# Four early weight chunks in the slots of the rows by source, and the elementwise softmax steps of two edge kinds on GpSimd

### What does this kernel compute?

```python
h = relu(layernorm(x))                                   # 256 x 1024
feat = concat([h[src], h[dst]], axis=1)                  # 8448 x 2048
e_f = concat([relu(feat[:128] @ W_hh + b_hh), relu(feat[128:768] @ W_oo + b_oo),
              relu(feat[768:] @ W_ho + b_ho)])           # each W is 2048 x 1024
logit = (e_f @ W_a + b_a)[:, 0]
alpha = softmax of logit over the edges with the same dst
z = segment_sum(alpha * h[src], dst)
nf2 = concat([h, z], axis=1)
x = x + concat([relu(nf2[:64] @ W_hn + b_hn), relu(nf2[64:] @ W_on + b_on)])
x = x + relu(layernorm(x)) @ Wd.T + l1_bias              # Wd: edge_weight added at [src, dst]
```

### Which lines change?

The four chunks that lay in `Gq[4:8]` now lie in `Gp[6:10]`, are loaded straight behind the first four ring chunks and the small inputs, and are used as hh chunks 9 to 12, behind the ring's (5 to 8). Gathers by destination wait for no hh chunk any more. GpSimd gathers six tiles by source, then eight by destination, then the other six by source, four of which wait for hh chunks 9 to 12. Four elementwise steps on `L_few` go from VectorE to GpSimd, behind its last gather, and the step with the maximum and the exponentials comes one lot later.

```diff
-PRE = PRE_HEAD + 4
+PRE_MID = list(range(PRE_HEAD + WSLOTS, PRE_HEAD + WSLOTS + 4))
+PRE = PRE_HEAD + len(PRE_MID)
+MID_SLOT = 6
...
+def order_of(q):
+
+    if q < SPLIT:
+        return q
+    return q + PRE_HEAD if q < SPLIT + WSLOTS else q + PRE
...
-    if gone < SPLIT:
-        return gone + 1
-    return gone + PRE + 1 if gone < TOPS else TOPS + PRE + (gone - TOPS) // 2 + 1
+    return order_of(gone) + 1 if gone < TOPS else TOPS + PRE + (gone - TOPS) // 2 + 1
...
-        pre += [Gq[:, WSLOTS + n, :] for n in range(PRE - PRE_HEAD)]
+        pre.update((n, Gp[:, MID_SLOT + i, :]) for i, n in enumerate(PRE_MID))
...
+            for n in PRE_MID:
+                load_early(n)
             for q in range(WSLOTS, TOPS + 2 * LATE_TOP):
...
-                if WSLOTS < q < SPLIT and q % 2 and q // 2 - 2 < PRE_HEAD or SPLIT <= q < SPLIT + PRE - PRE_HEAD:
-                    n = q // 2 - 2 if q < SPLIT else PRE_HEAD + q - SPLIT
-                    if q >= SPLIT:
-                        sp.wait_ge(s_wused, q - WSLOTS + 1)
-                    sp.dma_start(pre[n], weights[(SPLIT + n) * P:(SPLIT + n + 1) * P, :]).then_inc(s_pre[n], 16)
+                if WSLOTS < q < SPLIT and q % 2 and q // 2 - 2 < PRE_HEAD:
+                    load_early(q // 2 - 2)
...
+                elif 0 <= i - MID_SLOT < len(PRE_MID):
+                    pool.wait_ge(s_wused, SPLIT + PRE_MID[i - MID_SLOT] + 1)
...
-                elif i >= WSLOTS:
-                    pool.wait_ge(s_wused, SPLIT + PRE_HEAD + i - WSLOTS + 1)
...
-            for i in range(NP):
+            for i in range(MID_SLOT):
                 p_rows(i)
             for i in range(NQ):
                 q_rows(i)
+            for i in range(MID_SLOT, NP):
+                p_rows(i)
...
+            pool.wait_ge(s_invf, 1)
+            pool.wait_ge(s_Lfew, 2)
+            nc.gpsimd.tensor_tensor(L_few[:, :, :, :], L_few[:, :, :, :], inv_few[:, :, :, :], ALU.mult).then_inc(s_few1, 1)
+            pool.wait_ge(s_few1, 1)
+            nc.gpsimd.tensor_tensor(L_few[:, :, :, :], L_few[:, :, :, :], off_few[:, :, :, :], ALU.add).then_inc(s_Lsum, 1)
+            pool.wait_ge(s_exf, NT)
+            nc.gpsimd.tensor_tensor(L_few[:, :, :, :], L_few[:, :, :, :], few[:, :, :, :], ALU.mult).then_inc(s_few1, 1)
+            pool.wait_ge(s_few1, 2)
+            nc.gpsimd.tensor_tensor(A[:, :, :], L_few[:, 0, :, :], L_few[:, 1, :, :], ALU.add).then_inc(s_fewA, 1)
...
-                if g - LAST_OO == 1:
+                if g - LAST_OO == 2:
                     act.wait_ge(s_ef, 1)
...
-                dve.wait_ge(s_Lfew, 2)
-                chain(nc.vector.tensor_tensor(L_few[:, :, :, :], L_few[:, :, :, :], inv_few[:, :, :, :], ALU.mult))
-                chain(nc.vector.tensor_tensor(L_few[:, :, :, :], L_few[:, :, :, :], off_few[:, :, :, :], ALU.add))
+                dve.wait_ge(s_Lsum, 1)
...
-                if g - LAST_OO == 1:
+                if g - LAST_OO == 2:
                     few_max()
-                elif g - LAST_OO == 2:
-                    few_sums()
...
+                if c == 0:
+                    dve.wait_ge(s_fewA, 1)
...
-                    q = SPLIT + n - PRE
-                    if n < PRE:
+                    if n in pre:
                         pe.wait_ge(s_pre[n], 16)
+                        rows = pre[n]
                     else:
+                        q = SPLIT + n - (PRE_HEAD if n < PRE_MID[0] else PRE)
                         chunk_in(q)
-                    rows = pre[n] if n < PRE else W[:, q % WSLOTS, :]
+                        rows = W[:, q % WSLOTS, :]
```

More of the change, by code:

```diff
@@ L192, in gnn_block @@
         den = sb("den", [P, NT], f32)
-        pre = [pre_f[:, n, :] for n in (1, 2, 0)] + [pre_l[:, n, :] for n in range(2)]
-        pre += [Gq[:, WSLOTS + n, :] for n in range(PRE - PRE_HEAD)]
+        pre = dict(enumerate([pre_f[:, n, :] for n in (1, 2, 0)] + [pre_l[:, n, :] for n in range(2)]))
+        pre.update((n, Gp[:, MID_SLOT + i, :]) for i, n in enumerate(PRE_MID))
         psG = pb("psG", [P, 4, HALF], f32)
@@ L211, in gnn_block @@
         s_w = [sem(f"w_in{i}") for i in range(WSLOTS)]
-        s_pre = [sem(f"early_w_in{n}") for n in range(PRE)]
+        s_pre = {n: sem(f"early_w_in{n}") for n in pre}
         s_hi, s_lo, s_wused = sem("w_high_made"), sem("w_low_made"), sem("w_used")
@@ L232, in gnn_block @@
         s_ef, s_exf = sem("few_exp_in"), sem("few_exp_out")
+        s_invf, s_Lsum, s_few1, s_fewA = (sem("few_inverse_made"), sem("few_logits_made"), sem("few_step"),
+                                          sem("few_weights_made"))
         s_ed, s_ex, s_fall = sem("exp_in"), sem("exp_out"), sem("max_fall_out")
@@ L256, in load @@
             def load(q):
-                row = (q if q < SPLIT else q + PRE) * P
+                row = order_of(q) * P
                 sp.dma_start(W[:, q % WSLOTS, :], weights[row:row + P, :]).then_inc(s_w[q % WSLOTS], 16)
@@ L267, in _, with load_early @@
             sp.dma_start(bar[:, :], b_a.broadcast_to((P, 1))).then_inc(s_small, 16)
+            def load_early(n):
+                sp.dma_start(pre[n], weights[(SPLIT + n) * P:(SPLIT + n + 1) * P, :]).then_inc(s_pre[n], 16)
+            for n in PRE_MID:
+                load_early(n)
             for q in range(WSLOTS, TOPS + 2 * LATE_TOP):
@@ L712, in few_counts @@
                 chain(nc.vector.tensor_scalar(off_few[:, :, :, :], few[:, :, :, :], 0.5, NEG, ALU.is_lt, ALU.mult))
-                chain(nc.vector.tensor_scalar(off_few[:, :, :, :], off_few[:, :, :, :], bar[:, 0:1], None, ALU.add))
+                nc.vector.tensor_scalar(off_few[:, :, :, :], off_few[:, :, :, :], bar[:, 0:1], None, ALU.add
+                                        ).then_inc(s_invf, 1)
             def few_max():
-                dve.wait_ge(s_Lfew, 2)
-                chain(nc.vector.tensor_tensor(L_few[:, :, :, :], L_few[:, :, :, :], inv_few[:, :, :, :], ALU.mult))
-                chain(nc.vector.tensor_tensor(L_few[:, :, :, :], L_few[:, :, :, :], off_few[:, :, :, :], ALU.add))
+                dve.wait_ge(s_Lsum, 1)
                 for c in range(NT):
@@ L723, in few_max @@
                 nc.vector.tensor_scalar(nm[:, 0, :], mx[:, 0, :], -1.0, None, ALU.mult).then_inc(s_ef, 1)
[L725 to L728, removed]
             for n, t in enumerate(EARLY):
```

### Where does the old version spend its time?

One profiled execution on the slowest core, in us unless ns is written; L12 is line 12 of the kernel. 1 busy time (PEld: TensorE's weight loads), 2 busy tenths in 40 slices (PEclk: granted clock), 3 DMA queues, 4 the chain that ended last, 5 costly groups with the idle time before them and its releaser, 6 DMA issues.

```text
span 335.0 us, 4146 instructions
## 1 busy us (share of the span) xinstructions
PE 309.7 (92%) x1363; PEld 197.2 (59%) x1363; DVE 254.5 (76%) x433; ACT 176.7 (53%) x437; POOL 156.4 (47%) x148
## 2 busy tenths in 40 slices
PE   0899899999999999999999999969999988989995
PEld 0687588755667576556666655755753644633533
DVE  4646426457999998997688897599897969996244
ACT  3863333272467662878446557366534737752102
POOL 3210058206777777778546886377776300000000
PEclk9999899999999999999999999969997997999997
DMA  7999979996999999999999999999999999999203
GB/s 274 337 355 415 407 268 373 379 402 223 358 391 413 409 407 410 409 407 412 416 408 410 409 411 410 415 409 410 407 410 410 409 409 405 349 414 409 76 0 125
DMA packets 34425, 122.06 MB, mean 364 GB/s; under 512 B 4058, under 2 KB 4570, under 8 KB 34404
## 3 DMA queue, kind: packets, MB, share of 16 engines
q0 software_dynamic: 19008, 69.21, 52.8%
q1 hardware_dynamic: 14004, 47.34, 36.6%
q10 hardware_dynamic: 1392, 5.24, 3.9%
HBM read 115.49 MB, written 6.29 MB: 364 GB/s over the span
## 4 chain that ended last, share of the span: by engine, by line
DMA 32%; POOL 26%; PE 16%; DVE 11%; issue 9%; ACT 4%; ACTq 0%; DVEq 0%
DMA Gq<-q_ho,ids 24%; POOL Gq L382 14%; POOL Gp L368 13%; PE psG L849 7%; DMA W<-weights 4%; DMA q_ho<-T 3%; DVE Gp L667 2%; PE psG L1062 2%; DVE Gp L671 2%; DVE Wl L620 1%; ACT Wh L412 1%; PE psG L1057 1%; PE psG L1013 1%; PE psW L1051 1%; DMA xs<-x 1%
## 5 line engine op out<-in xcount | busy, mean ns | idle before, releaser
L667 DVE TENSOR_TENSOR Gp<-Gp,Gq 128x1024 f32<-128x1024 f32 x65 | 79.3, 1221 | 26.0 <-DMA Gq<-q_ho,ids 23.6
L382 POOL DMA_INDIRECT Gq<-q_ho,ids x60 | 69.3, 1155 | 48.5 <-DVE Gp L667 19.1
L368 POOL DMA_INDIRECT Gp<-p_ho,ids x60 | 68.4, 1140 | 46.5 <-DMA p_ho<-T 26.0
L991 PE MATMUL psG<-W,hT 128*128 128x512 f32 x192 | 85.8, 597 | 0.0
L671 DVE SCALAR_TENSOR_TENSOR Gp<-Gp,wa 128x1024 f32<-128x1024 f32 x65 | 79.1, 1217 | 0.3
L477 ACT ACTIVATE RW<-ohs,ewh 128x256 fp32r<-128x256 f32 x66 | 33.2, 504 | 57.4 <-DVE ohs L658 53.1
L991 PEld LDWEIGHTS psG<-W,hT 128*128 128x128 f32 x192 | 35.7, 192 | 39.7 <-issue 39.4
L899 PE MATMUL psW<-RW,ohd 128*128 128x256 f32 x264 | 44.9, 293 | 0.2
L899 PE MATMUL psA<-RL,ohd 128*128 128x256 f32 x240 | 37.9, 304 | 4.7 <-ACT RL L487 4.1
L899 PEld LDWEIGHTS psW<-RW,ohd 128*128 128x128 f32 x264 | 36.6, 191 | 3.5 <-issue 2.9
L899 PEld LDWEIGHTS psA<-RL,ohd 128*128 128x128 f32 x240 | 32.6, 202 | 10.1 <-ACT RL L487 9.4
(11 more groups left out here) (174 smaller groups left out, 360.2 us busy)
## 6 DMA issues: line engine op xcount, KB each, us to landing
W<-weights SPq DMA_DIRECT2D x63, 512.0 KB, 7.4
Gp<-weights SPq DMA_DIRECT2D x8, 512.0 KB, 9.6
Gq<-weights SPq DMA_DIRECT2D x4, 512.0 KB, 12.3
pre_f<-weights SPq DMA_DIRECT2D x3, 512.0 KB, 9.5
xs<-x SPq DMA_DIRECT2D x2, 512.0 KB, 3.7
h_rows<-h ACTq DMA_DIRECT2D x1, 1024.0 KB, 4.8
pre_l<-weights SPq DMA_DIRECT2D x2, 512.0 KB, 7.3
p_ho<-T ACTq DMA_DIRECT2D x2, 512.0 KB, 5.9
```

The costliest lines, as they stand in the source:

```text
L368: nc.gpsimd.indirect_dma_start(out=Gp[:, i % NP, :], out_offset=None, in_=p_oo if t <= OO_TILES else p_ho, in_offset=bass.IndirectOffsetOn ...
L382: nc.gpsimd.indirect_dma_start(out=Gq[:, i % NQ, :], out_offset=None, in_=q_oo if t <= OO_TILES else q_ho, in_offset=bass.IndirectOffsetOn ...
L667: nc.vector.tensor_tensor(Gp[:, i % NP, :], Gp[:, i % NP, :], Gq[:, i % NQ, :], ALU.add).then_inc(s_sum, 1)
L991: last = nc.tensor.matmul(psG[:, 2 * t + half, :], hT[:, k, t * P:(t + 1) * P], W[:, s, half * HALF:(half + 1) * HALF], start=u != 1 and k ...
```

### How long did it take before?

| what | before |
|---|---|
| time, median of 3 runs | 337.88 us |
| profiled execution, its own time | 336.81 us |
| its span | 335.0 us |
| PE busy | 309.7 us (92%) |
| DVE busy | 254.5 us (76%) |
| ACT busy | 176.7 us (53%) |
| POOL busy | 156.4 us (47%) |
| DMA | 122.06 MB, mean 364 GB/s |
| granted TensorE clock, mean | 0.969 |

### What happened to the run time?

New time over old: 1.0364, so slower.

The changed kernel took 350.19 us (median of 10 runs, 349.09 to 351.63), against 338.5 us for the kernel before beside it: a ratio of 1.0364, 95% interval 1.033 to 1.0399. It is slower by about 12 us. The forecast was 339.6 us with a range up to 344.5.

What follows compares the result with a forecast made beforehand. The prediction took DMA to bound the kernel, with VectorE's last tiles behind it. It summed +5.5 us of transfer debt and -3.5 us at the end to +2 us, giving 339.6 us, range 333.5 to 344.5.

Steps and rivals of the forecast that it cites:

- The head: At the kernel's start: four 512 KB chunks loaded ahead of the ring's fifth chunk, first table expected 2 to 4 us later.
- the wait for hh chunks 9 to 12: Middle: four gathers by source and GpSimd's later issues wait for PE to use these chunks, chunk 9 at 89.5 us; no term.
- the six gathers held back: Around the q_ho store: six row gathers by source move behind those by destination, 3.1 MB, 7.7 us at 409 GB/s.
- a faster store of q_ho: Beside the first gathers by source: storing q_ho should take about 6 us instead of 11.
- a ring that turns earlier: From 72 us: the ring turns from chunk 5 on, letting that stretch and the next carry more bytes.
- 1.6 MB more: Stretch from 72 us and the one behind it: about 1.6 MB more carried, 4 us given back.
- a debt of 4 to 7 us: Transfers left unmoved after the held-back gathers and what comes back: 4 to 7 us, entered in the sum as +5.5 us.
- 3.5 us gained at the end: VectorE's last tiles: four elementwise steps of 4.24 us leave for GpSimd, less perhaps 1 us of contention; entered as -3.5 us.
- The way to the other side: Debt made good before the last tiles, the end's 4.2 us counting in full: 333.7 us; chance of faster 0.32.

### Why was the prediction wrong?

**Main cause.** The change made the kernel 12 us slower because it left the DMA queues short of work between 64 and 112 us, in a kernel that otherwise runs them at about 410 GB/s to the last tiles. By 112 us 5.4 MB fewer had been moved, 13.1 us at 410 GB/s, and the profiled span grew by 13.4 us. Four gathers by source waited for TensorE to use hh chunks 9 to 12, the four weight chunks that now lay in their slots; GpSimd, which issues all gathers in program order, stood 11.34 us before the first of them. And six gathers by source no longer filled the queues while q_ho was made. It was shown by taking the causes away. When the four gathers no longer had to wait for these chunks (TensorE took other rows in their place, so that its hh logits are not the reference's), the kernel took 339.91 us in place of 350.19. When besides that all twelve gathers by source left ahead of those by destination, it took 336.73 us, ratio 0.9969 to the kernel before.

**What bounds the kernel.** The prediction said that DMA does, and that bytes not moved early are never made good. That held: in seven kernels (the changed one and six with a part of the change undone, moved or made alone) the debt, the bytes not moved by 112 us counted at 410 GB/s, gave the change of the span to within 1.2 us.

**The head.** The prediction expected the first table 2 to 4 us later from the four early loads. The first gather by source left 3.6 us later (48.12 against 44.54 us). By itself that costs nothing here: with the loads at the head but the gathers unhindered the kernel was not slower than before. It costs where the gathers hang on TensorE's chunk 9, because that moves as well: with the four loads moved to a later time, much as before the change, and the wait left in, the kernel took 346.15 us, some 4 us less.

**The step that failed: the wait for hh chunks 9 to 12, named and put at nothing.** The prediction counted the six gathers held back as 7.7 us and gave 4 us back for a faster store of q_ho and a ring that turns earlier ("can carry about 1.6 MB more (4 us)"); the difference, 3.7 us, became a debt of 4 to 7 us. That four gathers, and all that GpSimd issues next, wait for TensorE was said, with chunk 9 used at 89.5 us, but no term of the sum stood for it. With this wait taken away the debt measured 4.4 us, with it 13.1: the missing term is 8.7 us of debt, and 9 to 10 us of time. The eight gathers by destination were all issued within 10 us (73.4 to 83.1), and then GpSimd stood for 11.34 us, until 94.41 us. Chunk 9 came some 5 us later than the 89.5 us taken from before, as TensorE began the hh chunks 4.6 us later (71.5 against 66.9 us). Everything behind in GpSimd's program stood too: the ninth gather by destination left at 108.0 us in place of 88.6.

**The term with the wrong sign: 1.6 MB more.** The store of q_ho was indeed faster (a median of 2.7 us to landing in place of 10.1), and from 80 to 88 us the kernel moved 366 GB/s in place of 302. But from 72 to 112 us as a whole it moved (207 + 366 + 235 + 196 + 278) x 8 us = 10.3 MB, against (277 + 302 + 384 + 415 + 410) x 8 us = 14.3 MB: 4.0 MB less, not 1.6 MB more. The ring turned 6 us earlier (83.56 us in place of 89.51) and then stood from 90.45 to 104.56 us, because chunks 9 to 12 do not lie in it: seven loads in these 40 us, as many as before. Even without the wait they carried 353 GB/s, 14.1 MB, and no more than before. That the debt without the wait still came out in the forecast's 4 to 7 us was luck: from 64 to 72 us only 1.8 MB were missing there (152 GB/s in place of 383), not the 3.1 MB of six gathers, and that offset the 1.6 MB that did not come.

**The term that was mis-sized: 3.5 us gained at the end.** Four elementwise steps of 4.24 us were to leave VectorE's path, "less perhaps 1 us of contention" (that gives 3.24 us; the sum took 3.5). Made alone on the kernel before, this half of the change gave a ratio of 1.0027 (0.9994 to 1.006), no gain; putting the steps back in the changed kernel gave 350.11 us in place of 350.19. In the trace VectorE's instructions beside GpSimd's took 7.3 us longer: two one-hots of 0.34 us took 2.44 and 2.52, each ending some 0.15 us behind the GpSimd step beside it. The Trainium skill, page SBUF — State Buffer, section Who interferes with whom, states that the two engines share one pair of ports, which is locked for one of them: a VectorE instruction in a two-port mode and a GpSimd instruction shut each other out for the whole instruction, the one that comes second waiting, and a VectorE instruction with two inputs in SBUF contends with a GpSimd instruction that reads SBUF. The trace agrees: the one-hot took 2.44 us beside a GpSimd step that still had 2.30 us to run, and the add of two tiles 3.38 beside one that had 2.31. Why the 7.3 us did not show as a loss of 3 us is open; part of VectorE's time around them is waiting for rows anyway (1.0 us each before 281.24 and 295.03), and that a delay is hidden there was not shown.

**The way to the other side**, the forecast's rival that the debt would be made good because VectorE has tiles enough until 100 us, did not come about: VectorE ran out of rows at 106.9 us and stood 10.15 us, TensorE 6.05 us. When TensorE used the four early chunks ahead of the ring's, so that their slots came free some 10 us sooner, that pause was gone and the kernel still took 344.3 us. The debt alone gives the span with such a pause (9.3 against 9.6 us where the chunks were loaded later, with a pause of 10.05 us) and nearly so without it (6.6 against 7.8 us), so the pause goes with the debt and adds nothing that these spans show.

### What carries over to other kernels?

Where transfers bound a kernel, as here, price a change by the bytes moved up to the point from which the queues stay full: the difference of the bytes moved by then, divided by the full rate, gave the change of the end in seven kernels to within 1.2 us. A buffer lent out early must be free again before the queue has issued all else that it can: here one slot that was still held stopped GpSimd for 11.34 us, and with it a gather by destination that needed nothing of it. When a step of the sum is a wait, give it a term, even a rough one: the wait left out here was worth 9 to 10 us. And a step moved from VectorE to GpSimd is not gone from VectorE if the two then shut each other out, as they did here: compare the length of GpSimd's step (2.1 to 2.6 us) with what it replaces (0.7 to 1.2 us).

### What did the runs show that was not expected?

- GpSimd's elementwise steps took 2.62, 2.36, 2.39 and 2.14 us for what VectorE did in 1.15, 1.24, 1.15 and 0.70, and held up a VectorE instruction for all of their remaining time: the one-hot that takes 0.34 us took 2.44 beside them. It goes the other way too: a first step of 2.62 us had 2.22 us left when VectorE's add before it ended, and with the steps moved alone one of 3.16 us had 2.23 us left, so the time that it shared with the add brought it nothing.
- Two stores of 512 KB to q_ho landed in a median of 2.7 us when only six gathers had gone out before, 5.7 us with twelve and no weight load issued in the 8 us before them, and 10.1 us in the kernel before, which issued weight loads up to 64.46 us, between its two stores.
- After TensorE had stood 6.05 us for one-hots, its granted clock was 0.75 in the stretch from 112 to 120 us, a mean between its two levels (1.2 and 2.4 GHz), where it was 1.00 before the change; with the pause taken away (chunks used ahead of the ring's) it was 1.00 again. What that cost was not measured by itself.
